# Mask and decay taken off TensorE in the two cross attentions of a two-layer decoder

## The diff under test

In the first loop the mask matmuls go from `head` and, past the first six quads, from the two blocks of later queries in `ahead` (the block of earlier queries keeps its own). GpSimd sets the masked exponentials to zero in `PT` with one selection per head, for which `values` now waits; VectorE adds a table (`LATER`) and takes the maximum in one instruction for each head. GpSimd masks the keys of a quad for two heads, ScalarE for the other two, and the lead is six quads long. In the second loop `off_blocks` and `bias` go for heads past the lead of 22; VectorE adds a table (`BIAS`, filled at the start of the lead) within the maximum. In that lead each step is followed by three filler matmuls, not one. The diff is cut to the lines changed and their neighbours, without two changes of buffer sizes.

```diff
@@ -710,9 +710,11 @@
 NQ = NH // 4
-AHEAD = 5
+AHEAD = 6
+SHARED = 7
 HELD = 8
 QK = 4 * S
+LEAST = -3.0e38
 NCOL = 3 * P
@@ -763,11 +766,11 @@
-def masked(pool, n):
+def masked(pool, n, heads=4):
     c = quad(n)[2]
-    pool.tensor_tensor(held(n).rearrange("p (i k) -> p i k", i=4),
-                       over(KS[:, c:c + S].bitcast(F32), 4, 1), over(BAND, S, 2), ALU.mult)\
+    pool.tensor_tensor(held(n)[:, 0:heads * S].rearrange("p (i k) -> p i k", i=heads),
+                       over(KS[:, c:c + S].bitcast(F32), heads, 1), over(BAND[:, 0:heads], S, 2), ALU.mult)\
         .then_inc(n_("masked"), 1)
@@ -777,7 +780,10 @@
         pool.memset(MASK, 0.0).then_inc(n_("zeroed"), 1)
-        pool.wait_ge(n_("zeroed"), 2)
+        pool.memset(LATER, 0.0).then_inc(n_("zeroed"), 1)
+        pool.wait_ge(n_("zeroed"), 3)
+        pool.affine_select(out=LATER, in_=LATER, compare_op=ALU.is_ge, fill=-BIG, base=P,
+                           pattern=[[-1, S]], channel_multiplier=1).then_inc(n_("later"), 1)
         pool.affine_select(out=MASK, in_=MASK, compare_op=ALU.is_ge, fill=-BIG, base=0,
@@ -952,15 +958,17 @@
                 pe.wait_ge(n_("masked"), n + 1)
+                wait(pe, "masked_act", n - SHARED + 1)
                 keys = held(n).rearrange("p (i k) -> p i k", i=4)[:, :, 0:P]
...
             else:
-                pe.matmul(PS[:, u, :], QS[:, c + P:c + S], held(n)[:, (u - 1) * 2 * S:u * 2 * S],
-                          start=True, stop=True, skip_group_check=True)
-                last = pe.matmul(PS[:, u, :].rearrange("p (x c) -> p x c", x=2)[:, :, P:S], MASK,
-                                 over(identb[:, :], 2), start=False, stop=True, skip_group_check=True)
+                last = pe.matmul(PS[:, u, :], QS[:, c + P:c + S], held(n)[:, (u - 1) * 2 * S:u * 2 * S],
+                                 start=True, stop=True, skip_group_check=True)
+                if n < AHEAD:
+                    last = pe.matmul(PS[:, u, :].rearrange("p (x c) -> p x c", x=2)[:, :, P:S], MASK,
+                                     over(identb[:, :], 2), start=False, stop=True, skip_group_check=True)
             last.then_inc(n_("A"), 1)
@@ -979,8 +987,6 @@
                              skip_group_check=True)
-            last = pe.matmul(to[:, 0:NCOL].rearrange("p (x c) -> p x c", c=P)[:, 0:3:2, :], identb[:, :],
-                             over(MASK, 2), start=False, stop=True, skip_group_check=True)
             last.then_inc(n_("S"), 1)
@@ -996,7 +1002,7 @@
             if t == 0:
-                pe.wait_ge(n_("exp"), slot(4 * q + 3) + 1)
+                pe.wait_ge(n_("kept"), 4 * q + 4)
                 if j == 0:
@@ -1078,7 +1084,15 @@
             dve.wait_ge(n_("A"), 3 * n + u + 1)
-            if u == 0:
+            if u and n >= AHEAD:
+                for i in range(2):
+                    pos_ = 4 * g + 2 * u - 2 + i
+                    last = dve.tensor_tensor_reduce(
+                        out=PS[:, u, i * S:(i + 1) * S], in0=PS[:, u, i * S:(i + 1) * S], in1=LATER,
+                        scale=1.0, scalar=LEAST, op0=ALU.add, op1=ALU.max,
+                        accum_out=M[b % 2][:, 1, pos_:pos_ + 1])
+                last.then_inc(n_("max"), 1)
+            elif u == 0:
                 dve.tensor_reduce(M[b % 2][:, 0, 4 * g:4 * g + 4],
@@ -1114,6 +1128,7 @@
                 maximum(n, u)
+        dve.wait_ge(n_("later"), 1)
         for h in range(NH):
@@ -1151,14 +1166,24 @@
-        for n in range(4, NQ):
-            wait(pool, "S", 4 * (n - HELD + 1))
+        for n in range(4, SHARED):
             masked(pool, n)
-            if n % 4 == 1:
-                split(n // 4 - 1)
-            if n in (6, 7, 8, 10):
-                bias_added((6, 7, 8, 10).index(n))
-        split(B - 1)
+        split(0)
+        bias_added(0)
+        for h in range(NH):
+            b, m = divmod(h, H)
+            pool.wait_ge(n_("exp"), slot(h) + 1)
+            kept = PT[:, h % 8, 0:NCOL].rearrange("p (x c) -> p x c", c=P)[:, 0:3:2, :]
+            pool.affine_select(out=kept, in_=kept, compare_op=ALU.is_ge, fill=0.0, base=0,
+                               pattern=[[0, 2], [1, P]], channel_multiplier=-1).then_inc(n_("kept"), 1)
+            n = h // 4 + SHARED
+            if h % 4 == 0 and n < NQ:
+                wait(pool, "S", 4 * (n - HELD + 1))
+                masked(pool, n, 2)
+            if m == 9 and b + 1 < B:
+                split(b + 1)
+            if h in (6, 14, 22):
+                bias_added((6, 14, 22).index(h) + 1)
@@ -1190,6 +1215,14 @@
             exponentials(n)
+            q = n // 4 + SHARED
+            if n % 4 < 2 and q < NQ:
+                wait(act, "S", 4 * (q - HELD + 1))
+                c, x = quad(q)[2], 2 + n % 4
+                copied = act.activation(held(q)[:, x * S:(x + 1) * S], KS[:, c:c + S].bitcast(F32),
+                                        ACT.Copy, scale=BAND[:, x:x + 1])
+                if x == 3:
+                    copied.then_inc(n_("masked_act"), 1)
             if b and m == 4:
@@ -1428,6 +1461,8 @@
 rec = cut(32).rearrange("p (x m) -> p x m", x=4)
+BIAS = cut(2 * S)
+LEAST = -3.0e38
 O = PS[:, 6, :]
@@ -1477,10 +1512,10 @@
             c0 = P * t if causal else S * t
-            pe.matmul(PS[:, a % 3, c0:c0 + KEYS[t]],
-                      QS[r:r + 32, bass.ds(stack_col(b, g) + t * P, P)],
-                      KS[r:r + 32, bass.ds(stack_col(b, g), KEYS[t])],
-                      start=(t == 0), stop=True, skip_group_check=True)
+            return pe.matmul(PS[:, a % 3, c0:c0 + KEYS[t]],
+                             QS[r:r + 32, bass.ds(stack_col(b, g) + t * P, P)],
+                             KS[r:r + 32, bass.ds(stack_col(b, g), KEYS[t])],
+                             start=(t == 0), stop=True, skip_group_check=True)
@@ -1503,6 +1538,13 @@
+        def bias_table():
...
+            for t in range(2):
+                pe.matmul(PS[:, 6, S * t:S * t + S], SEL[0:32, t * P:(t + 1) * P],
+                          EQ[0:32, S * t:S * t + S], start=(t == 0), stop=True, skip_group_check=True)
+            bias(6, False).then_inc(n_("biasp"), 1)
...
         def begin(h):
@@ -1522,16 +1564,19 @@
                             begin_ahead(leads[k])
-                        score_q(leads[k], t)
+                        scored = score_q(leads[k], t)
+                        if t and leads[k] >= LEAD:
+                            scored.then_inc(n_("A"), 1)
                 for k in range(2):
...
                         less_max(heads[k], t)
-                    if leads and not causal:
+                    if leads and leads[k] < LEAD:
                         off_blocks(leads[k], t)
...
             for a in leads:
-                bias(a % 3, False).then_inc(n_("A"), 1)
+                if a < LEAD:
+                    bias(a % 3, False).then_inc(n_("A"), 1)
@@ -1587,11 +1632,14 @@
-        keep_busy(12)
+        keep_busy(6)
+        bias_table()
+        keep_busy(6)
         for a in range(0, LEAD, 2):
             step([], [a, a + 1])
-            keep_busy(1)
+            keep_busy(3)
         maxima(0)
+        pe.wait_ge(n_("bias"), 1)
         for n in range(0, NH, 2):
@@ -1623,6 +1671,14 @@
             dve.wait_ge(n_("A"), a + 1)
+            if a >= LEAD:
+                for t in range(2):
+                    last = dve.tensor_tensor_reduce(
+                        out=PS[:, a % 3, t * S:t * S + S], in0=PS[:, a % 3, t * S:t * S + S],
+                        in1=BIAS[:, t * S:t * S + S], scale=1.0, scalar=LEAST, op0=ALU.add, op1=ALU.max,
+                        accum_out=M[b % 2][:, t, pos_:pos_ + 1])
+                last.then_inc(n_("max"), 1)
+                return
             dve.tensor_reduce(M[b % 2][:, :, pos_],
@@ -1657,6 +1713,7 @@
             maximum(a)
+        dve.wait_ge(n_("bias"), 1)
         for n in range(NH):
@@ -1723,13 +1780,15 @@
+        act.wait_ge(n_("biasp"), 1)
+        act.activation(BIAS, PS[:, 6, :], ACT.Copy).then_inc(n_("bias"), 1)
         maxima(0)
...
             exponentials(n)
-            if b and m == 4:
+            if b and m == 3:
                 outputs(b - 1)
```

More of the change, by code:

```diff
@@ L727, in cross_causal @@
                      for u in range(2)]
-            cut, at = arena(cx, 4700)
+            cut, at = arena(cx, 5220)
             MASK = cut(P, BF16)
@@ L733, in cross_causal @@
             BAND = cut(4)
+            LATER = cut(S)
             start_of_rest = at[0]
@@ L1220, in cross @@
             parts = [own(f"parts{u}_", 4 * G, F32R)[:, :].rearrange("p (k a t) -> p k a t", k=2, a=2) for u in range(2)]
-            cut, at = arena(cx, 8300 if causal else 5800)
+            cut, at = arena(cx, 8300 if causal else 6900)
             MASK = cut(P, BF16)
```

## The computation

```python
# L0 cross attention: q from the normed x, keys and values from ctx; 8 batches of 256 rows, 16 heads of 8
qh = (q @ Wq.T + bq).reshape(Bb, Lq, H, hd).transpose(0, 2, 1, 3)
kh = (kv @ Wk.T + bk).reshape(Bb, Lkv, H, hd).transpose(0, 2, 1, 3)
vh = (kv @ Wv.T + bv).reshape(Bb, Lkv, H, hd).transpose(0, 2, 1, 3)
scores = jnp.einsum('bhqd,bhkd->bhqk', qh, kh) * scale
mask = jnp.arange(Lkv)[None, :] <= jnp.arange(Lq)[:, None]
scores = jnp.where(mask[None, None], scores, -jnp.inf)
attn = jax.nn.softmax(scores, axis=-1)
out = jnp.einsum('bhqk,bhkd->bhqd', attn, vh)
...
# L1 cross attention: no mask, a decay by distance
scores = jnp.einsum('bhqd,bhkd->bhqk', Q, K) / jnp.sqrt(jnp.float32(Dk))
decay = -time_decay * jnp.abs(pos[:, None] - pos[None, :])
scores = scores + decay[None, None, :, :]
attn = jax.nn.softmax(scores, axis=-1)
ctx = jnp.einsum('bhqk,bhkd->bhqd', attn, V)
...
# the whole: x is [8, 256, 128], each block adds to x
x = x + _L0_attn_ref(_layernorm(x), ...)
x = x + _L0_xattn_ref(ctx_1024, _layernorm(x), ...)
x = x + _L0_ffn_ref(_layernorm(x), ...)
x = x + _L1_attn_ref(_layernorm(x), ...)
x = x + _L1_xattn_ref(_layernorm(x), ctx_1024, ctx_1024, ...)
x = x + _L1_ffn_ref(_layernorm(x), ...)
```

## Where the time went without the edit

| what | value |
|---|---|
| median of 3 runs | 949.05 us (943.98 to 952.4) |
| the profiled execution: time, span | 948.55 us, 946.8 us |
| busy, share of the span: TensorE, VectorE, ScalarE, GpSimd | 92%, 55%, 42%, 20% |
| first loop: first and last exponential start | 148.4, 281.9 us |
| second lead: first filler matmul | 514.54 us |
| second loop: first and last exponential start | 545.1, 685.6 us |
| granted clock, 180 to 250 us | 1.00 |
| granted clock, 516 to 524, 524 to 552, 552 to 556, 560 to 650 us | 0.84, 0.50, 0.98, 1.00 |
| second lead, start of a step to the next (two heads) | 518.57 to 520.37 us; 537.04 to 539.44 us |
| GpSimd, masking the keys of one quad | 1,893 ns |
| ScalarE, an exponential in the first and in the second loop | 491 and 597 ns |

### Profiler output for the unedited kernel

The page is one execution under the profiler, slowest core; times in us unless marked ns, Lnnn a source line. Parts: engine busy times, 40 slices in busy tenths (PEclk is TensorE's granted clock), DMA queues, the critical chain, the costliest instruction groups (busy, mean ns, idle before and its releaser), DMA issues. The chain is left out here.

```text
span 946.8 us, 18180 instructions
## 1 busy us (share of the span) xinstructions
PE 873.3 (92%) x7196; PEld 536.3 (57%) x7196; DVE 517.2 (55%) x1384; ACT 399.5 (42%) x741; POOL 184.8 (20%) x325
## 2 busy tenths in 40 slices
PE   3789889999998879998988999999999999999996
PEld 2647557777774555554755666666554444444442
DVE  4563655555524886997565556666152243444354
ACT  3344434545555743112444055555644533333311
POOL 4305327445303112550302000100000000000000
PEclk9999999999999999998999589999999999999999
DMA  5000100000000000000010000000050886766777
GB/s 198 1 1 1 45 0 2 2 1 1 2 1 1 1 1 1 1 1 0 1 45 1 1 3 3 4 4 3 3 179 13 173 186 140 163 148 158 153 177 179
DMA packets 12676, 47.26 MB, mean 50 GB/s; under 512 B 1840, under 2 KB 3888, under 8 KB 8496
## 3 DMA queue, kind: packets, MB, share of 16 engines
q1 hardware_dynamic: 12592, 46.10, 20.1%
HBM read 44.52 MB, written 1.57 MB: 49 GB/s over the span
## 5 line engine op out<-in xcount | busy, mean ns | idle before, releaser
L2447 PE MATMUL PS<-AR 128*128 128x512 f32 x256 | 126.7, 594 | 4.3 <-DVE AR L2356 4.3
L2417 PE MATMUL PS<-AR 128*128 128x512 f32 x256 | 126.2, 592 | 0.0
L1626 DVE TENSOR_REDUCE AR<-PS 128x2 f32<-128x512 f32 x128 | 82.9, 687 | 60.5 <-PE PS L1502 60.4
L1713 ACT ACTIVATE AR<-PS 128x512 f32<-128x512 f32 x128 | 71.1, 596 | 62.5 <-PE PS L1502 62.5
L1174 ACT ACTIVATE AR<-PS 128x384 f32<-128x384 f32 x128 | 62.7, 491 | 58.7 <-PE PS L982 58.7
L2356 DVE TENSOR_TENSOR AR<-AR,VA 128x512 f32<-128x512 f32 x64 | 43.9, 692 | 79.1 <-PE PS L2447 46.3
L2447 PEld LDWEIGHTS PS<-AR 128*128 128x128 f32 x256 | 48.2, 190 | 67.2 <-issue 57.2
L2417 PEld LDWEIGHTS PS<-AR 128*128 128x128 f32 x256 | 48.3, 190 | 58.8 <-issue 57.8
L1086 DVE TENSOR_REDUCE AR<-PS 128x2 f32<-128x512 f32 x64 | 43.6, 688 | 45.8 <-PE PS L962 42.6
L769 POOL TENSOR_TENSOR RING<-KS,AR 128x1024 fp32r<-128x1024 f32 x32 | 60.4, 1893 | 40.8 <-PE PS L982 27.7
L2376 ACT ACTIVATE VA<-PS 128x512 f32<-128x512 f32 x64 | 38.1, 598 | 56.4 <-PE PS L2417 56.4
(11 more groups left out here) (350 smaller groups left out, 1786.6 us busy)
## 6 DMA issues: line engine op xcount, KB each, us to landing
AR<-gates SPq DMA_DIRECT2D x64, 512.0 KB, 6.7
AR<-in_ctxT SPq DMA_DIRECT2D x8, 256.0 KB, 3.1
AR<-in_wup SPq DMA_DIRECT2D x8, 256.0 KB, 5.1
AR<-in_wdown SPq DMA_DIRECT2D x8, 256.0 KB, 6.3
W<-in_wts SPq DMA_DIRECT2D x2, 768.0 KB, 9.5
X<-in_x SPq DMA_DIRECT2D x4, 256.0 KB, 4.0
out_x<-AR SPq DMA_DIRECT2D x4, 256.0 KB, 2.1
RO<-in_rows SPq DMA_DIRECT2D x1, 738.0 KB, 6.9
```

Source lines behind the costliest of these rows:

```text
L1626: dve.tensor_reduce(M[b % 2][:, :, pos_], PS[:, a % 3, 0:NCOL].rearrange("p (x c) -> p x c", x=NBLK), AX_X, ALU.max).then_inc(n_("max"), 1)
L1713: act.activation(PT[:, h % 8, 0:NCOL], PS[:, 3 + slot(h) % 3, 0:NCOL], ACT.Exp)\
L2417: pe.matmul(to, WU[:, k * P:(k + 1) * P], chunk(HT, c), start=True, stop=True)\
L2447: pe.matmul(acc(c), WD[:, k * P:(k + 1) * P], hw[n % 3], start=False, stop=True, skip_group_check=True).then_inc(m_("down"), 1)
```

## A guess before measuring

Both changed loops were taken as bound on TensorE's queue, the first by its work, the second by a chain through other engines. The sum was 949 - 10 - 12 - 5 = 922 us, range 906 to 941.

## On the chip

Change in run time: -3.6%.

The changed kernel takes 914.32 us (median of 4 runs, 912.52 to 914.6), against 948.1 us before: a ratio of 0.9639 with a 95% interval of 0.9594 to 0.9685. The profiled execution took 914.26 us with a span of 912.4 us.

| stretch | before | after | difference |
|---|---|---|---|
| start to the first lead | 134.4 | 134.6 | +0.2 |
| first lead | 14.0 | 15.9 | +1.9 |
| first loop | 133.5 | 119.3 | -14.2 |
| between the loops, unchanged code | 232.6 | 230.9 | -1.7 |
| second lead | 30.6 | 25.7 | -4.9 |

A forecast was written before the change was run, and what follows sets the result against it.

The forecast's parts named there:

- First loop, TensorE's work: First loop: TensorE's matmuls bound a quad of heads; six masks taken off save 0.64 us of 4.36, about 11 over 26 quads.
- First loop, what is given back: First loop: 0.2 us per quad returns for weight loads the masks had hidden; stalls from values waiting for a selection cost 2.
- Second loop, the chain: Second loop: a score waits for a maximum held up by decay and bias matmuls; without them 53 steps save 12 us.
- Second loop, what bounds it now: Second loop after the change: VectorE 1.55 us per step plus 0.2, the exponential's chain near 1.7; a step taken as 1.8.
- the step that failed: Second loop: a step of two heads was put at 2.03 us, falling to 1.8, and 53 such steps counted.
- Second lead: Second lead: denser filler fits in a wait; with the clock held, a step returns from 2.41 us to 1.8, about 5 in all.
- The slower side: Second loop: a 0.55 us pass makes steps 2.4 us (+20); with GpSimd behind in the first, about 965; slower 0.07.

## Review

### Why the prediction was right

The forecast was 922 us, as a sum of 10 us from the first loop, 12 from the second and 5 from the second lead; measured were 914.3 us, and 12.3 (14.2 less 1.9 in its lead), 16.6 and 4.9. **The main causes are three: masks taken off a TensorE that bounds the first loop (14 us); in the second loop, at full clock, two waits that went, one for a maximum released earlier (8 us) and one for an output copy moved by one head (8 us); and a lead kept at full clock (5 us).** A fall of the clock early in the second loop took some 4 us back.

- **First loop, TensorE's work: right.** It was forecast to go from 4.36 to 3.9 us per quad of heads. In the traces a batch of four quads took 17.85 us before and 15.97 after, 4.46 and 3.99 us per quad (by the starts of the exponentials). With the heads' masks alone back on TensorE the loop takes 8.4 us more and with those of the later query blocks alone 5.4, nearly all of the 14.2 that it gained.
- **First loop, what is given back: right in sum, wrong in its parts.** The forecast put the six masks of a quad at 0.64 us, although six times its own 0.12 us is 0.72, and gave back 0.2 us per quad for weight loads no longer hidden and 2 us in all for waits. A head with its query block fell from 0.84 us to 0.64, by 0.20 of the 0.24 us of its two masks, so that the loads give back less: at most 0.04 us there. The waits give back more: idle time that GpSimd's selection ended, before the value matmuls and their weight loads, adds up to as much as 9.8 us. The selection itself, estimated at 0.43 us, takes 0.41. The Trainium skill ("TensorE: Matmul & The Clock Gate", Back-to-back issue gap) states that weight load and matmul together set the spacing in such a stream. The 0.04 us are in keeping with that, but no run here measures the loads by themselves.
- **Second loop, the chain: right.** TensorE's next score waited for a maximum that VectorE could only start once later matmuls were through. With every matmul left out as in the change, but the semaphore given later, a plain step (two heads, no odd work) goes from 1.70 us to 1.94 and a batch (16 heads, eight steps) from 15.47 us to 16.66.
- **Second loop, what bounds it now: nearly right.** The sum took 1.8 us per step and named the exponential's chain at 1.7 and VectorE at 1.75. A plain step takes 1.70 us. With VectorE's work cut by a quarter of a microsecond per step the kernel took 913.5 us, within 1 us of the changed one: the chain binds, not VectorE. The Trainium skill ("Perfetto Trace Analysis", Identifying the Most-Contended Engine) takes the engine of highest occupancy as the one to improve first (TensorE is judged by other measures there). VectorE was busy 79.9 of 88 us here (91%), and freeing it gained almost nothing; the trace disagrees.
- **Second loop, the step that failed: an omission.** The sum took one plain step (2.03 us) for all of them and left out the one-line move of ScalarE's copy of a finished output. A batch took 18.09 us before, 2.26 per step: the step with that copy took 2.86, and four others with odd work 2.09 to 2.47. With the copy put back inside the pair of exponentials TensorE waits 1.19 us for it and a batch takes 16.62 us, 1.15 more; the kernel took 928.5 us, but in that run the clock fell more often too. The late release (1.19 us) and the copy (1.15) make 2.34 of the 2.62 us that a batch gained. At most some 0.3 us are left to the matmuls taken off, net of VectorE's longer pass, if the parts add up; that remainder was not measured by itself.
- **Luck in that term.** Without the copy a batch gained some 1.5 us, about 10 us over 6.6 batches (an estimate: 2.62 less 1.15 for each), where the forecast had 12 for the chain. That the term came out too small and not too large is the work of a move it did not count.
- **Second lead: right in size, its condition only half so.** A step was to fall from 2.41 to 1.8 us with the clock held, and took 1.80. The lead shortened by 4.9 us, and with one filler matmul per step put back in place of three it takes 31.6 us and not 25.7. But the clock fell all the same, 1 us into the loop, for some 14 us. In a kernel with the same second loop and no fall the loop took 119.5 us and not 123.9, so that this costs 4.4 us.
- **The slower side**, a fused pass of 0.55 us into PSUM, did not come: it is 0.38 us from one to the next.

### What to carry over

In a loop of several engines, ask of each semaphore which instruction carries it: the same matmuls with the release some 0.6 us later took 921.3 us and not 914.3. Count a whole period of the loop, with the steps that do the odd work, not one plain step; the odd step held a wait of 0.96 us that one line removed. And when work leaves a bound engine, undo its parts one at a time: busy shares named neither the gain nor the new bound. TensorE stood at 92% before and after; in the second loop after, its records fill 87.8 of 88 us and VectorE's 79.9, while plain steps begin with a wait for an exponential.

### What was not expected of the hardware

- In the changed kernel TensorE's clock fell to its 1.2 GHz level in the first microseconds of the second loop, where the engine had stood idle for 0.8 and 0.4 us waiting for ScalarE, and stayed there for 14 us; in two other kernels with the same second loop it was down for some 3 us, or not at all. Those two stand idle there for the same 0.8 and 0.4 us, so that these waits alone do not decide it; what does, stays open. By this alone two of these kernels differ by up to 4.4 us.
- VectorE's fused pass over 256 columns, read from and written to PSUM, with a read of its accumulator behind it, takes 0.38 us from one to the next: the 0.14 us of that read overlap with the next pass.
- ScalarE's copy of 128x256 from SBUF, scaled by a column, takes 504 ns, a plain one of the same shape from PSUM in the same loop 0.38 us. Source and scale both differ, and no run here separates them.
